# A Mamba block with top-2 experts on one core: one activation table set for exp and ln, and small VectorE steps rewritten

## The chip, the cores and the metric

One Trainium2 chip, one of its cores. The metric is device time in microseconds (us) of one launch. Engines: PE is the matrix engine (PEld its weight loads), DVE is VectorE, ACT is ScalarE, POOL is GpSimd, SP issues DMAs. A core's SBUF is its working memory, PSUM holds what PE writes, here eight banks of 128 partitions x 512 fp32.

## The reference, cut to what matters

```python
# x: (8, 1024, 512) fp32; one Mamba layer, then one layer of 8 experts, each behind a layer norm
xz = layernorm(x) @ in_proj_w.T            # split in x_ssm and z, 512 columns each
x_conv = silu(conv4(x_ssm) + conv_b)       # causal, four taps per channel
B, C, d = split(x_conv @ x_proj_w.T)       # 16, 16 and 1 columns
delta = softplus(d)
h = exp(delta * A[n]) * h + delta * B[n] * x_conv   # for each token, 512 channels x 16 states
y = (sum_n C[n] * h[n] + D * x_conv) * silu(z)
x = x + y @ out_proj_w.T
t = layernorm(x)
w, e = top2(softmax(t @ router_w.T + router_b))     # normalised to sum one
x = x + sum_k w[k] * (t @ expert_weights[e[k]])
```

## The kernel before, in words

The 8192 tokens are cut into 16 blocks of T = 512 (two make a sequence), and the 512 channels into C = 4 parts of 128. Iteration j of the outer loop (j = -1 to 18) does four things interleaved: the scan of block j, the preparation of block j+1 (norm, input projection, convolution, silu, the small projection, softplus), the closing of block j-1 (output projection, residual, second norm, router, weights, scatter of its rows to the experts), and a share of the tiles of earlier tokens that go through their expert, with their gathering and adding.

The scan sets the beat. An iteration has N * C = 64 places, one for each state n and channel part c. At a place ACT writes exp(A[n] * dt) to a PSUM bank (`decay`, L930), POOL has multiplied x_conv by the row B[n] for two parts at once (`u`, L786, 128x1024, four buffers of which a pair is made once the scans of the pair before last are done), DVE runs the recurrence with a scan instruction (L1094), PE transposes the state (L1265), and DVE adds it, times C[n], to the sum (`h_sum`, L1102; ACT for n = 0, L939). Only two or three of the eight banks hold decays, so ACT runs at most two or three scans ahead.

All other steps have a place written out by hand: tables (`PREP`, `POST`, `EXPERTS`, ...) give each a number from 0 to 66, and every engine walks the same sorted list in its own order, with semaphores between engines. An engine is in order: a step that waits holds what stands behind it.

The steps that the change and the prediction touch:

- `norm_stat` (L944 to 957, ACT): sum, mean, squares with accumulation, four times a block. At j = -1, place 4 to 16, it is the first thing the kernel computes, on rows that the first DMAs bring. `norm_rstd` (L767 to 776, POOL) turns a pair of them into factor and shift, `norm_apply` (L969) and `norm_evict` (L974) follow on ACT, with a transpose on PE between. The first input projection waits for all four.
- `silu_x` (L1002 to 1007, ACT, place 38.55): four silus of 128x512 on x_conv of block j+1. The x projection (L1306) waits for all four, then follow `dt_exp` (L1016 to 1023, ACT, place 43.88: Abs, Exp, Ln, the softplus), `dt_plus` (L1123) and `b_scale` on DVE, then the store of B and its broadcast reload by SP.
- `silu_z` (L1008 to 1011, ACT, place 63.2): one silu of 128x2048 over z of block j+1. Its result is read by POOL in `y_gate` (L805) of iteration j+2, places 6.25 to 11.23. Block 0 has its z and its silu at the start of iteration 0 (`FIRST_GATE`, L191, the silu at place 9).
- ACT holds one table set of functions at a time. In this kernel the compiler's pass puts a table load in front of each ACTIVATE whose function is not in the set then active: Silu, Exp and Ln each bring one. Copy, Square, Identity and Abs need none of their own.
- `gate_top` (L1159 to 1169, DVE, place 31.83): a cast of the experts' indices to fp32 (`top_lane`, L1162), then `below_top` (L1163) and `pick` (L1167), both tensor_tensor on SBUF tiles. `row_of` (L1174 to 1192) computes places in the experts' row buffer and ends with a cast.
- `new_group` (L1193 to 1230, DVE, place 6 of every second iteration): fourteen dependent operations on 128x8 to 128x128 that make the table of tiles. The first (L1204) masks an int32 tile with a constant, a tensor_scalar.

## Time and profile before

| | us |
|---|---|
| median of three runs | 2710.67 (2710.31 to 2716.07) |
| the profiled execution's own time | 2706.66 |
| its span, first to last instruction | 2704.8 |
| busy: PE, DVE, POOL, ACT | 2265.1, 2192.0, 1792.0, 1689.7 |
| ACT table loads | 97, each 1.283 |

The scans run from 68 to 2500 us; the steady state, in which all four strands run, lasts from about 600 to 2280 us, with iterations of 150 to 155 us. Behind 2500 us the last tiles of the experts and the last rows follow. A timeline row gives start, duration, engine, line, what is written and read, and in brackets how long the engine stood idle before it and who released it; "x2" is two instructions merged in a row. Busy time on an engine matters only where the chain that sets the end passes through it.

### The profile page before, as it was taken

The numbers are of one execution on the slowest core, as the hardware profiler recorded it, in microseconds if no ns is written. First come the engines' busy times: TensorE is split into PE (matmuls) and PEld (weight loads), VectorE is DVE, ScalarE is ACT, GpSimd is POOL, SyncE is SP. The second block draws the span as 40 slices with busy tenths as digits, with TensorE's granted clock in tenths as the row PEclk, the third lists the DMA queues.
The fourth block names the chain that finished last, engine by engine and source line by source line (L and its number), as shares of the span: only waits on it lengthen the run. The fifth ranks groups of instructions, "written<-read, shape, count | busy, mean of one in ns | idle before, by whom it ended". The sixth has DMA issues, their size and how long they took to land.

```text
span 2704.8 us, 34829 instructions
## 1 busy us (share of the span) xinstructions
PE 2265.1 (84%) x9510; PEld 1308.8 (48%) x9510; DVE 2192.0 (81%) x2888; ACT 1689.7 (62%) x3057; POOL 1792.0 (66%) x1354
## 2 busy tenths in 40 slices
PE   5667777798988888798988889798988889798986
PEld 2435443455545454455545455454545455455432
DVE  1798989899898989899898989989898989878200
ACT  4656575667676686667676676667676676555321
POOL 0556676657576776768686776768686776758351
PEclk9778788899999999999998999999999999999998
DMA  2773421324234454435444444435344353447785
GB/s 92 274 278 110 138 93 43 103 74 133 83 121 116 123 151 111 141 102 160 110 144 123 115 153 110 144 102 168 110 134 136 106 155 106 138 140 195 209 230 144
DMA packets 192572, 366.29 MB, mean 135 GB/s; under 512 B 22912, under 2 KB 22912, under 8 KB 192384
## 3 DMA queue, kind: packets, MB, share of 16 engines
q1 hardware_dynamic: 144272, 263.26, 30.3%
q0 software_dynamic: 28672, 67.13, 11.5%
q10 hardware_dynamic: 19440, 33.69, 3.4%
q8 instruction: 83, 1.36, 0.2%
q14 instruction: 105, 0.86, 0.1%
HBM read 212.73 MB, written 151.26 MB: 135 GB/s over the span
## 4 chain that ended last, share of the span: by engine, by line
PE 32%; DVE 17%; POOL 14%; issue 11%; ACT 5%; DMA 2%; SPq 0%; DVEq 0%; POOLq 0%; ACTq 0%
PE bank L1250 12%; PE bank L1254 11%; PE bank L1265 7%; DVE h L1094 7%; POOL u L786 7%; DVE acc L1102 6%; ACT bank L930 2%; POOL sz L810 2%; DVE xc L1115 2%; PE bank L1245 1%; ACT L930 1%; POOL x_out L884 1%; DVE top_lane L1162 1%; DMA xe<-row_scratch 1%; ACT L1023 1%
## 5 line engine op out<-in xcount | busy, mean ns | idle before, releaser
L786 POOL TENSOR_TENSOR u<-xc,b_ring 128x1024 f32<-128x1024 f32 x512 | 1232.9, 2428 | 605.7 <-DVE h L1094 477.0
L930 ACT ACTIVATE bank<-dt,neg_a 128x512 f32<-128x512 f32 x1024 | 698.0, 687 | 489.3 <-DVE h L1094 434.9
L1265 PE MATMUL bank<-ident,h 128*128 128x128 f32 x4096 | 631.4, 288 | 224.2 <-DVE h L1094 114.4
L1265 PEld LDWEIGHTS bank<-ident,h 128*128 128x128 f32 x4096 | 503.1, 148 | 541.3 <-issue 202.5
L1094 DVE TENSOR_TENSOR_SCAN h<-bank,h_last,u 128x512 f32<-128x512 f32 x512 | 653.4, 1278 | 105.7 <-ACT bank L930 75.2
L1094 DVE TENSOR_TENSOR_SCAN h<-bank,u 128x512 f32<-128x512 f32 x512 | 623.2, 1220 | 110.0 <-ACT bank L930 71.8
L1102 DVE SCALAR_TENSOR_TENSOR acc<-bank,ct,acc 128x512 f32<-128x512 f32 x960 | 699.1, 729 | 6.0 <-PE bank L1265 5.5
L1250 PE MATMUL bank<-w_exp,xeT 128*128 x764 | 375.3, 614 | 51.6 <-ACT xeT L1063 19.2
L1254 PE MATMUL bank<-w_exp,xeT 128*128 x764 | 361.0, 595 | 0.0
L1250 PE MATMUL bank<-xnT,w_in 128*128 128x512 f32 x512 | 257.0, 626 | 21.7 <-DVE acc L1102 19.0
L1254 PE MATMUL bank<-xnT,w_in 128*128 128x512 f32 x512 | 243.3, 598 | 0.0
L1254 PEld LDWEIGHTS bank<-w_exp,xeT 128*128 128x128 f32 x764 | 141.3, 192 | 153.7 <-issue 153.7
L1250 PEld LDWEIGHTS bank<-w_exp,xeT 128*128 128x128 f32 x764 | 133.1, 193 | 169.3 <-issue 168.9
L1115 DVE SCALAR_TENSOR_TENSOR xc<-bank,w_conv,xc 128x511 f32<-128x511 f32 (+2 forms) x192 | 141.1, 741 | 32.2 <-ACT edge L993 31.9
L1070 ACT ACTIVATE ye<-bank 128x512 f32<-128x512 f32 x165 | 96.4, 584 | 101.8 <-PE bank L1254 91.4
L884 POOL DMA_INDIRECT x_out<-result_scratch,rows_of x88 | 143.4, 1630 | 24.8 <-DMA x_out<-result_scratch,rows_of 11.0
L1063 ACT ACTIVATE xeT<-bank 128x512 f32<-128x512 f32 x191 | 110.7, 587 | 77.7 <-PE bank L1265 58.8
L1250 PEld LDWEIGHTS bank<-xnT,w_in 128*128 128x128 f32 x512 | 91.5, 199 | 106.9 <-issue 73.5
L1254 PEld LDWEIGHTS bank<-xnT,w_in 128*128 128x128 f32 x512 | 91.4, 193 | 81.9 <-issue 81.9
L1250 PE MATMUL bank<-w_out,sz 128*128 128x512 f32 x256 | 123.4, 605 | 3.1 <-POOL sz L810 3.1
L1265 PE MATMUL bank<-ident,xe 128*128 128x128 f32 x660 | 104.3, 282 | 24.4 <-DMA xe<-row_scratch 23.7
L1254 PE MATMUL bank<-w_out,sz 128*128 128x512 f32 x256 | 120.4, 592 | 0.0
(156 smaller groups left out, 2305.7 us busy)
## 6 DMA issues: line engine op xcount, KB each, us to landing
b_ring<-b_scratch SPq DMA_DIRECT2D x256, 256.0 KB, 3.7
xe<-row_scratch SPq DMA_DIRECT2D x165, 256.0 KB, 3.0
result_scratch<-ye SPq DMA_DIRECT2D x165, 256.0 KB, 2.8
row_scratch<-x_out ACTq DMA_DIRECT2D x32, 1024.0 KB, 5.6
x<-in_x SPq DMA_DIRECT2D x66, 256.0 KB, 4.6
x_scratch<-x SPq DMA_DIRECT2D x64, 256.0 KB, 2.1
xn<-in_x SPq DMA_DIRECT2D x62, 256.0 KB, 3.2
x_out<-x_scratch SPq DMA_DIRECT2D x44, 256.0 KB, 3.7
```

What stands on the lines that cost most here:

```text
L786: nc.gpsimd.tensor_tensor(out=u[:, at:at + 2, :], in0=xc[:, half, 2 * k:2 * k + 2, :], in1=b_ring[:, n % ROWS:n % ROWS + 1, :].to_broadcas ...
L810: nc.gpsimd.tensor_tensor(out=sz[:, 1 - half, c, :], in0=xc[:, 1 - half, c, :], in1=sz[:, 1 - half, c, :], op=ALU.mult).then_inc(y_gated, 1)
L884: nc.gpsimd.indirect_dma_start(x_out[:, q % 2, :], None, res_dram[g % 3][:, :], bass.IndirectOffsetOnAxis(ap=rows_of[g % 3][:, pos * Q + q ...
L930: nc.scalar.activation(decay_bank(j, n, c)[:], dt[:, half, :], ACT.Exp, scale=neg_a[:, c, n:n + 1]).then_inc(decay_ready, 1)
L1063: nc.scalar.activation(xeT[:, tile % 2], ps[:].rearrange("p (k t) -> p k t", k=C), ACT.Copy).then_inc(free, 1)
L1070: nc.scalar.activation(ye_of(tile), ps[:], ACT.Copy).then_inc(free, 1)
L1094: nc.vector.tensor_tensor_scan(out=h[:, n % 2, c, :], data0=decay_bank(j, n, c)[:], data1=u[:, g % UR, :], initial=first, op0=ALU.mult, op ...
L1102: nc.vector.scalar_tensor_tensor(out=acc[:, q, :], in0=hT_bank(k)[:], scalar=ct[:, ip, q, m:m + 1], in1=acc[:, q, :], op0=ALU.mult, op1=AL ...
L1115: nc.vector.scalar_tensor_tensor(out=xc[:, 1 - half, c, away:T], in0=ps[:, 0:T - away], scalar=w_conv[:, c, EDGE - away:TAPS - away], in1= ...
L1250: nc.tensor.matmul(ps, left(k), right(k), start=(k == 0), stop=False)
L1254: last = nc.tensor.matmul(ps, left(k), right(k), start=False, stop=(k == C - 1))
L1265: last = nc.tensor.transpose(ps[:, k * P:(k + 1) * P], tile(k), ident[:])
```

## The change

1. ACT's table loads are written by hand. `natural_log_exp_and_others`, a set with Exp and Ln, is loaded once at the start; `silu_x` loads `silu_and_others` ahead of its wait, and after the silus the exp and ln set is loaded again. There are then 35 loads.
2. `silu_z` leaves place 63.2. The silu of block j's z is done in iteration j right behind `silu_x`, between the same two loads; for the last block in iteration 15 at place 9, with two loads of its own. `FIRST_GATE` has no silu.
3. The statistics of the first block (j = -1) move from ACT to DVE: bn_stats, bn_aggr, and two small tensor_scalars for each 128x512 tile.
4. The cast at L1162 is gone: `pick` compares with the uint32 indices directly. The cast at L1192, and in `new_group` the mask, the cast, and three tensor_scalars, become tensor_tensor or scalar_tensor_tensor with a tile of constants (`whole_tiles`, `ones`, a tile of zeros, `row_limit`) as second tensor input. Three small memsets on POOL fill these at the start.

```diff
-    GATE_STEPS_OF_Z = ("z_project", "z_project_end", "z_evict", "silu_z")
+    GATE_STEPS_OF_Z = ("z_project", "z_project_end", "z_evict")
     def prepare_in(j):
+        if j == BLOCKS - 1:
+            return [(9, ("silu_z", 0))]
...
+        else:
+            steps += [(at, ("silu_z", 0)) for at in PREP["silu_x"]]
+            steps.sort(key=lambda x: (x[0], x[1][0].startswith("silu"), x[1][0]))
...
+            nc.scalar.preload_act_table_set("natural_log_exp_and_others")
...
                     elif s[0] == "norm_stat":
                         q = s[1]
                         if p == 0:
-                            act.wait_ge(first_loaded[q], 16)
...
+                            squared[0] += 1
+                            continue
...
                     elif s[0] == "silu_x":
+                        nc.scalar.preload_act_table_set("silu_and_others")
...
+                        if j < 0:
+                            nc.scalar.preload_act_table_set("natural_log_exp_and_others")
                     elif s[0] == "silu_z":
-                        of = j + s[2]
-                        wait_used(act, j, ("z_project", C - 1, s[2]))
-                        nc.scalar.activation(sz[:, of % 2], sz[:, of % 2], ACT.Silu).then_inc(sz_ready, 1)
+                        if j == BLOCKS - 1:
+                            nc.scalar.preload_act_table_set("silu_and_others")
+                        wait_used(act, max(j - 1, 0), ("z_project", C - 1, int(j > 0)))
+                        nc.scalar.activation(sz[:, half], sz[:, half], ACT.Silu).then_inc(sz_ready, 1)
+                        nc.scalar.preload_act_table_set("natural_log_exp_and_others")
...
+                    elif s[0] == "norm_stat" and p == 0:
+                        q = s[1]
+                        dve.wait_ge(first_loaded[q], 16)
+                        nc.vector.bn_stats(out=first_stat[:, q, :], in_=xn_of(p, q)).then_inc(first_half, 1)
+                        dve.wait_ge(first_half, q + 1)
+                        nc.vector.bn_aggr(out=first_mv[:, q, :], in_=first_stat[:, q, :]).then_inc(first_mv_ready, 1)
...
-                        nc.vector.tensor_copy(top_lane[:], top_at[:, :, 0:TOP]).then_inc(gate_step, 1)
...
-                                                in1=top_lane[:].rearrange("p q (k a) -> p q k a", a=1).to_broadcast([P, Q, TOP, E]),
+                                                in1=top_at[:, :, 0:TOP].rearrange("p q (k a) -> p q k a", a=1).to_broadcast([P, Q, TOP, E]),
...
-                        nc.vector.tensor_copy(row_at[:, tiles, :], row_f32[:, tiles, :]).then_inc(rows_ready, 1)
+                        nc.vector.tensor_tensor(out=row_at[:, tiles, :], in0=row_f32[:, tiles, :],
+                                                in1=mask_before[0][:, 0, :].rearrange("p (q k) -> p q k", q=Q), op=ALU.add).then_inc(rows_ready, 1)
...
-                        link(nc.vector.tensor_scalar(tiles_i[:], fill[:], -P, None, ALU.bitwise_and))
-                        link(nc.vector.tensor_copy(tiles_f[:], tiles_i[:]))
+                        link(nc.vector.tensor_tensor(out=tiles_i[:], in0=fill[:], in1=whole_tiles[:], op=ALU.bitwise_and))
+                        link(nc.vector.tensor_tensor(out=tiles_f[:], in0=tiles_i[:], in1=mask_before[0][:, 0, :], op=ALU.add))
```

## Rows read from the trace of the kernel before

**Rows 1.** Page of the profile, busy time of every engine.
```profile
PE 2265.1 (84%) x9510; PEld 1308.8 (48%) x9510; DVE 2192.0 (81%) x2888; ACT 1689.7 (62%) x3057; POOL 1792.0 (66%) x1354
```

**Rows 2.** Busy time by stage; columns: PE, PEld, DVE, ACT, POOL, clock, DMA.
```profile
600.00:2280.00 1680.00, 1487.92 (x6480) 864.84 (x6478) 1501.30 (x1965) 1147.82 (x2085) 1210.54 (x904) 0.98 0.43 126
...
2500.00:2705.00 205.00, 158.36 (x496) 79.07 (x494) 20.08 (x70) 51.49 (x100) 75.36 (x70) 0.91 0.72 195
```

**Rows 3.** Waits, 600 to 2280: waiting line <- releaser: us, times, longest.
```profile
DVE h L1094 <- ACT bank L930: 89.2, 105, 2.5
```

**Rows 4.** Groups of ACT by line: busy us, mean ns | idle before.
```profile
L930 ACT ACT_TABLE_LOAD x47 | 60.3, 1283 | 0.8
...
L1011 ACT ACTIVATE sz<-sz 128x2048 f32<-128x2048 f32 x16 | 30.6, 1911 | 0.2
...
L1007 ACT ACT_TABLE_LOAD x16 | 20.5, 1283 | 12.4 <-DVE xc L1122 12.2
L1023 ACT ACT_TABLE_LOAD x16 | 20.5, 1283 | 0.3
L1011 ACT ACT_TABLE_LOAD x16 | 20.5, 1283 | 0.3
...
L1021 ACT ACT_TABLE_LOAD x1 | 1.3, 1283 | 0.0
```

**Rows 5.** Timeline around dt_exp: start us, us, engine, line, [idle before].
```profile
1065.73 0.69 DVE L1127 SCALAR_TENSOR_TENSOR dt<-bank,sp 128x512 f32<-128x512 f32 x1 [1.31 <-issue]
...
1067.67 1.22 DVE L1094 TENSOR_TENSOR_SCAN h<-bank,u 128x512 f32<-128x512 f32 x1 [0.48 <-ACT bank L930]
```

**Rows 6.** Timeline around silu_x, one visit of each parity.
```profile
903.83 1.28 DVE L1094 TENSOR_TENSOR_SCAN h<-bank,h_last,u 128x512 f32<-128x512 f32 x1 [1.10 <-ACT bank L930]
...
910.15 1.28 DVE L1094 TENSOR_TENSOR_SCAN h<-bank,h_last,u 128x512 f32<-128x512 f32 x1 [0.48 <-POOL u L786]
...
1048.96 1.28 ACT L1007 ACT_TABLE_LOAD   x1 [0.55 <-DVE xc L1122]
```

**Rows 7.** Timeline around silu_z: block 0, then one of the steady state.
```profile
92.63 1.22 DVE L1094 TENSOR_TENSOR_SCAN h<-bank,u 128x512 f32<-128x512 f32 x1 [5.18 <-ACT bank L930]
...
1102.72 4.67 POOL L786 TENSOR_TENSOR u<-xc,b_ring 128x1024 f32<-128x1024 f32 x2
...
1105.60 1.28 DVE L1094 TENSOR_TENSOR_SCAN h<-bank,h_last,u 128x512 f32<-128x512 f32 x1 [1.64 <-ACT bank L930]
```

**Rows 8.** Timeline of the start, and one DVE group by line.
```profile
4.71 1.28 ACT L952 ACT_TABLE_LOAD   x1 [4.71 <-DMA xn<-in_x]
...
11.18 1.52 ACT L972 ACTIVATE xn<-xn,shift,rstd 128x512 f32<-128x512 f32 x2 [1.48 <-POOL shift L776]
...
22.65 3.75 PE L1250 MATMUL bank<-xnT,w_in 128*128 128x512 f32 x4 [0.73 <-issue]
...
L1149 DVE TENSOR_TENSOR x<-bank,x 128x512 f32<-128x512 f32 x64 | 44.1, 689 | 42.7 <-PE bank L1254 42.6
```

**Rows 9.** The two slow small operations of DVE by line, and one in the timeline.
```profile
L1162 DVE CAST top_lane<-top_at 128x8 f32<-128x8 uint32 x16 | 29.1, 1816 | 0.0
L1204 DVE TENSOR_SCALAR tiles_i<-fill 128x8 int32<-128x8 int32 x9 | 11.1, 1229 | 0.0
...
1032.95 2.35 POOL L786 TENSOR_TENSOR u<-xc,b_ring 128x1024 f32<-128x1024 f32 x1 [3.62 <-DVE h L1094]
1033.43 1.90 DVE L1162 CAST top_lane<-top_at 128x8 f32<-128x8 uint32 x1
```

**Rows 10.** DVE over SBUF alone beside small POOL work; two POOL lines, ns min/median/max.
```profile
1048.03 1.04 POOL L846 TENSOR_TENSOR recip<-prob_sum,minus_one 128x4 f32<-128x4 f32 x1 [0.85 <-DVE prob_sum L1173]
1048.71 0.17 DVE L1122 TENSOR_TENSOR xc<-xc,edge_sum 128x12 f32<-128x12 f32 x1
...
L851 POOL TENSOR_TENSOR top_prob<-top_prob,recip x16: 202/210/236, 297.4 to 2583.1; 128x8 f32<-128x8 f32 x16
...
L847 POOL TENSOR_TENSOR top_prob<-prob,recip x16: 196/202/203, 295.4 to 2581.1; 128x8 f32<-128x8 f32 x16
```

More of the change, by code:

```diff
@@ L107, in mamba_moe_kernel @@
         "silu_x": [38.55],
-        "silu_z": [63.2],
         "dt_project": [41.44],
@@ L188, in steps_in @@
                 for index, at in zip(INDEX.get(kind, [(i,) for i in range(len(places))]), places)]
-    GATE_STEPS_OF_Z = ("z_project", "z_project_end", "z_evict", "silu_z")
-    FIRST_GATE = [(0.2 + 2 * c, ("z_project" + end, c, 0)) for c in range(C) for end in ("", "_end")] + [(1.6 + 2 * c, ("z_evict", c, 0)) for c in range(C)] + [(9, ("silu_z", 0, 0))]
+    GATE_STEPS_OF_Z = ("z_project", "z_project_end", "z_evict")
+    FIRST_GATE = [(0.2 + 2 * c, ("z_project" + end, c, 0)) for c in range(C) for end in ("", "_end")] + [(1.6 + 2 * c, ("z_evict", c, 0)) for c in range(C)]
     def prepare_in(j):
+        if j == BLOCKS - 1:
+            return [(9, ("silu_z", 0))]
         if not -1 <= j <= BLOCKS - 2:
@@ L388, in mamba_moe_kernel @@
         total = sb("total", [P, Q])
+        first_stat = sb("first_stat", [P, Q, 6])
+        first_mv = sb("first_mv", [P, Q, 2])
         spread = sb("spread", [P, Q])
@@ L447, in mamba_moe_kernel @@
         tiles_i = sb("tiles_i", [P, E], i32)
+        whole_tiles = sb("whole_tiles", [P, E], i32)
         tiles_f = sb("tiles_f", [P, E])
@@ L488, in mamba_moe_kernel @@
         total_ready = sem("total_ready")
+        first_half = sem("first_half")
+        first_mv_ready = sem("first_mv_ready")
         stat_ready = sem("stat_ready")
@@ L745, in _ @@
             nc.gpsimd.memset(minus_one[:], -1.0).then_inc(const_step, 1)
+            for k in range(2):
+                nc.gpsimd.memset(row_limit[:, k:k + 1], float((k + 1) * REGION - P)).then_inc(const_step, 1)
+            nc.gpsimd.memset(whole_tiles[:], -P).then_inc(const_step, 1)
             nc.gpsimd.memset(mask_before[0][:, 0, :], 0.0).then_inc(const_step, 1)
@@ L1103, in steps_of @@
                                                        in1=acc[:, q, :], op0=ALU.mult, op1=ALU.add).then_inc(summed, 1)
+                    elif s[0] == "norm_stat" and p == 0:
[4 more added lines that the diff above has]
+                        nc.vector.bn_aggr(out=first_mv[:, q, :], in_=first_stat[:, q, :]).then_inc(first_mv_ready, 1)
+                        dve.wait_ge(first_mv_ready, q + 1)
+                        nc.vector.tensor_scalar(mean[:, q:q + 1], first_mv[:, q, 0:1], -1.0, None, ALU.mult).then_inc(mean_ready, 1)
+                        nc.vector.tensor_scalar(spread[:, q:q + 1], first_mv[:, q, 1:2], float(D), None, ALU.mult).then_inc(stat_ready, 1)
                     elif s[0] == "conv":
@@ L1216, in steps_of @@
                             done_tiles(dve, rows_stored, FIRST_TILE[g - 1])
-                        link(nc.vector.tensor_scalar(past[:, 0, :], tiles_to[:], tile_at[:, 0:1], None, ALU.is_le))
+                        link(nc.vector.scalar_tensor_tensor(out=past[:, 0, :], in0=tiles_to[:], scalar=tile_at[:, 0:1], in1=ones[:, 0:E],
+                                                            op0=ALU.is_le, op1=ALU.mult))
                         link(nc.vector.scalar_tensor_tensor(out=past[:, 1, :], in0=tiles_to[:], scalar=tile_at[:, 0:1], in1=tiles_f[:],
@@ L1220, in steps_of @@
                         link(nc.vector.tensor_reduce(passed[:], past[:], AX.X, ALU.add))
-                        link(nc.vector.tensor_scalar(tile_expert[g % 2][:], passed[:, 0:1], float(E - 1), None, ALU.min))
+                        link(nc.vector.scalar_tensor_tensor(out=tile_expert[g % 2][:], in0=passed[:, 0:1], scalar=float(E - 1), in1=ones[:, 0:1],
+                                                            op0=ALU.min, op1=ALU.mult))
                         link(nc.vector.scalar_tensor_tensor(out=row_f[:], in0=passed[:, 0:1], scalar=float(CAP), in1=passed[:, 1:2],
                                                             op0=ALU.mult, op1=ALU.subtract))
-                        nc.vector.tensor_scalar(tile_row[g % 2][:], row_f[:], tile_at[:, g % 2:g % 2 + 1], float((g % 2 + 1) * REGION - P),
-                                                ALU.add, ALU.min).then_inc(table_step, 1)
+                        nc.vector.scalar_tensor_tensor(out=tile_row[g % 2][:], in0=row_f[:], scalar=tile_at[:, g % 2:g % 2 + 1],
+                                                       in1=row_limit[:, g % 2:g % 2 + 1], op0=ALU.add, op1=ALU.min).then_inc(table_step, 1)
                         dve.wait_ge(table_step, base + TABLE_STEPS)
@@ L1235, in _ @@
         def _(pe):
-            pe.wait_ge(const_step, 14)
+            pe.wait_ge(const_step, 17)
             def take(j, key):
```

16 lines of the change are left out of this document (7 added, 9 removed).

## The prediction

> **What bounds the kernel now.** I read the busy times first [rows 1]: over the span DVE and PE are near each other, so no engine is the bound throughout. The table by stage says more [rows 2]. From 600 to 2280 us DVE is busy 1501 of 1680 us (89%), PE 89% too, ACT 68%, POOL 72%. Behind 2500 us DVE does 20 us of work in 205 and PE carries the end: what the change touches hardly lies there, so nothing is won or lost in it. Next the waits [rows 3]: of the some 179 us in which DVE stood still in the steady state, 89 went by on decays that ACT had not written yet. So there are two ways to win in the middle: take work off DVE, or take away what keeps ACT from its decays. ACT has idle time elsewhere; a table load costs only where the two or three decay banks run dry behind it. So I went through the timeline of DVE around each of the 97 loads and noted its gaps. All sums below are made against the profiled execution's own 2706.66 us (span 2704.8), which is 4.0 us under the median of the runs, 2710.67; the sum is then put under the median.
>
> **Table loads, in all.** 47 + 16 + 16 + 16 + 1 in the groups of ACT [rows 4], and the first one [rows 8], are 97; 35 remain, 62 x 1.283 = 79.5 us of ACT go. Most of it is cover already: what counts is DVE's gaps, by place.
>
> **dt_exp (the gain I am surest of).** Per block two loads go, one ahead of Ln and one ahead of the next decay. DVE waits 1.31 us in front of `dt_plus` and 0.48 in front of the scan after it [rows 5]. With Ln 1.28 us earlier and the decay 2.57 us earlier both gaps go but for hundredths. The pattern is the same in twelve steady visits (1.73 to 1.94 us each, 21.3 in all) and weaker in the three before (2.0 in all): -23.3 us. POOL is next: behind this place it has its u, two scatters and a gather in a row, and it waits for DVE again a few places on, so it can catch up. I take the whole; the other end, with POOL taking back what it had not itself waited for, is -10.
>
> **silu_x with silu_z behind it.** ACT's block there is load, four silus, load. The silu of z adds 1.91 [rows 4]. Against that the first load now stands ahead of the wait for the convolution's edge, so that the 0.55 us that ACT idles there in every second visit [rows 6] are used. The next decay comes 1.36 us later in six of the twelve steady visits and 1.9 in the other six, and DVE already waits for it now (1.10 us in one parity [rows 6], 1.31 in the other), so nothing covers the addition. Two or three scans further on DVE is held by POOL's u today (0.48 us [rows 6]; 0.31 in the other parity), and that wait is absorbed: about +1.05 and +1.2 us, 13.5 over twelve. In the first three visits, two of which idle over 4 us ahead of the load, I get +2.2 together. Sum +15.7; not below +8 (half covered), and not above 15 x 1.91 = +28.7.
>
> **silu_z gone from place 63.2.** This looked like the larger half of the gain and is not. DVE waits 1.64 us there for a decay [rows 7], but the u that the same scan reads is made at 1102.72 as the first of two in 4.67 us, so it is there at 1105.06, and the scan starts at 1105.60: only about 0.5 of the 1.64 comes back, then POOL, with two scatters ahead of that u, is the last. In the other parity the gap is 1.05 and u ends 0.1 ahead of the scan: nothing comes back. Over the last ten visits that is five times 0.5 and five times 0.07, 2.9 us; over the first five 1.6, 0, 1.6, 0.5 and 1.6. Sum -8.2 (ends: -3, and -18.8 if POOL moves up with the rest). Block 0 is a case by itself: the silu at place 9 of iteration 0 holds ACT 4.47 us, and DVE waits 5.18 [rows 7]: -4.4. In iteration 15 the same block of 4.47 us comes in anew at place 9, where ACT has no block to prepare: +1.6, the wait of the other visits. z is read two iterations after its projection, so nobody waits for the later silu: `y_gate` finds it done by half an iteration.
>
> **The start.** The four statistics run on ACT, in two pairs, the second behind the first one's normalisation; the projection starts at 22.65 [rows 8]. On DVE each tile is one pass over 128x512 and three tiny dependent operations. No row shows bn_stats; the nearest is a pass over 128x512 fp32 of 0.69 us [rows 8], and I take 1.25 us for a tile. Data is there at 4.71 [rows 8]. The first pair is done at about 7.2, factors from POOL at 8.5, applied at 8.55 instead of 11.18 [rows 8]; the second pair is done at 9.7 and goes through behind it, and the projection starts near 15.2: -7.4 us. If bn_stats takes twice a pass, the second pair ends 2.8 us later and -4.6 is left. Everything up to the first scan is one chain, so this goes through in full. On the same chain stand the loads ahead of Exp and Ln in the first softplus, 2 x 1.28 [rows 4]: -2.6. Together -10.0 (ends -7 and -11).
>
> **The small DVE operations.** Here is the choice on which the number hangs. The cast at L1162 takes 1.82 us in the mean for eight numbers a partition, the mask at L1204 1.23 [rows 9]. The timeline says why: the cast begins at 1033.43 while POOL's u runs from 1032.95 to 1035.30, and ends at 1035.33. It is no cost of casting, it is a wait for POOL's end; fifteen of the sixteen look so, and the mask is long or short by how much of a u is left. The other casts and tensor_scalars take 0.15 to 0.23, as no long POOL operation runs beside them, and rewriting them brings nothing. So the question is whether what now stands in that place waits too: `below_top`, `pick`, and the mask as a tensor_tensor, all with two inputs in SBUF. No row has such an operation beside a u; all heavy DVE work has one input in PSUM. For its running free: the edge's addition, two SBUF inputs, runs in 0.17 us inside a POOL power of 1.04 us [rows 10], seven times, and the products at L1187 do the same. But that POOL operation reads eight numbers and computes for the rest of its time. Against it: the POOL product at L851 has the shape of L847, and its longest is 236 ns against 203 [rows 10]; the long ones are those beside which L1187 runs. So DVE operations with two SBUF inputs and POOL do get in each other's way while POOL reads, and a u reads throughout. I take this side: the wait passes from the cast to `below_top`, and from the mask to its new form, and what goes is the tail of an operation, 0.1 us a time, -2 us in all.
> The Trainium skill (SBUF — State Buffer, "SBUF: two separate sides") has the pair of ports that VectorE and GpSimd share as a lock held for a whole instruction, asked for by a DVE operation in a two-port mode, or by one with two SBUF inputs against a GpSimd operation that reads SBUF. By that rule the new forms wait as the old ones do and this part brings nothing; without its second half it brings 36 us. The power at L846 reads SBUF and doesn't hold the edge's addition, so "for the whole instruction" is not what this trace shows.
>
> **Sum.** -23.3 + 15.7 - 8.2 - 4.4 + 1.6 - 10.0 - 2 = -30.6. 2710.67 - 30.6 = 2680.
>
> **The rivals.**
> 1. The two-input forms run free. The cast falls away whole, 29.1 us, and the masks shrink from 11.1 to 9 x 0.16 = 1.4 [rows 9]: 38.8, less 0.5 that lies in the end stage and the 2 already counted, 36 more. All of it is DVE time in stretches where DVE is full, and POOL is idle afterwards, waiting for a scan. 2680 - 36 = 2644.
> 2. Little comes back: POOL, with its scatters and gathers between the u's just there, takes the dt gain down to -10, silu_z gives -3, and silu_x costs the 28.7 that it can. Then -10 + 28.7 - 3 - 4.4 + 1.6 - 10 - 1 = +1.9, 2712. Against it: in the dt visit POOL itself waits for DVE right after.
> 3. Slower by one mechanism: the merged visit keeps ACT from its decays 1.91 us longer in one piece, and the empty banks don't refill before `dt_exp` comes five places later. It then costs all of 28.7 us and a second wait of about 1 us at each of the fifteen, since ACT writes the decays one by one behind DVE: 28.7 + 15 = 43.7 against 46.3 of all other terms is about even; with the dt gain also cut to -10 it is +10.7, 2721. It decides from where silu_x costs more than 46.3 / 15 = 3.1 us a block.
> 4. The change doesn't do what it says: if the compiler's own loads stayed beside the written ones, 97 + 35 would stand. The dt term and the 2.6 of the start fall away, and each visit of silu_x pays a load twice, 15 x 1.28 = 19: -7.4 - 8.2 - 4.4 - 2 + 15.7 + 1.6 + 19 = +14.3, 2725.
>
> **How the numbers follow.** Forecast (2664 to 2697): 0.58. Rival 1 (2632 to 2660): 0.29. Rival 2: 0.06. Rival 3: 0.05. Rival 4: 0.02. The range is to hold 0.8: the forecast's case and the greater part of rival 1, 2638 to 2697. The forecast's own range is 2664 to 2697. A difference of 0.2% (5.4 us) is about what a measurement of this kernel can tell from none. Faster: 0.58 + 0.29 and a third of rival 2, 0.89; within: 0.04; slower, rivals 3 and 4: 0.07.
>
> **What would show it.** Table loads: 35 in place of 97, none at the softplus. DVE's gap at `dt_plus` near zero; at the scan behind silu_x 2.5 to 3 us where it was 1.1 to 1.3; at the turn of the iteration a gap under 1.2 us, put down to POOL's u. The projection at 14 to 17 us. Decisive for the number: the duration of `below_top`. At 1.9 us, ending with a u, the forecast holds; at 0.18 rival 1 does. Wrong would be the forecast if POOL's share of waiting for DVE fell to nothing (rival 2), or if a second gap on decays stood between silu_x and `dt_plus` (rival 3).

## The result, and the profile after

The changed kernel takes **2693.66 us** (median of four, 2690.27 to 2697.11); the runs of the kernel before beside them have 2710.49. The ratio is 0.9935, with a 95% interval of 0.9915 to 0.9955: faster by 17 us, between 12 and 23. The forecast was 2680, 31 us faster. The sign and the range held, and the size was missed by almost half.

The profiled execution of the changed kernel took 2697.11 us (span 2695.0). It is the slowest of its four, while the profiled execution of the kernel before, at 2706.66, is faster than every other execution of that kernel on record. So the two traces differ by 9.6 us only. I use them for places and the medians for sizes.

Busy times, then the windows, in the columns of [rows 1] and [rows 2]:

```profile
PE 2283.4 (85%) x9510; PEld 1327.0 (49%) x9510; DVE 2183.6 (81%) x2888; ACT 1600.8 (59%) x2975; POOL 1791.5 (66%) x1357
```

```profile
600.00:2280.00 1680.00, 1492.80 (x6452) 872.39 (x6451) 1488.15 (x1950) 1088.52 (x2039) 1208.37 (x907) 0.97 0.43 126
```

ACT lost 89 us of work. DVE lost 8, and in the middle it is less busy than before, 1488 for 1501: it waits more. Its waits on decays, [rows 3] before, grew from 89.2 to 112.9 us. Part of that was forecast, the longer gap behind `silu_x`; the rest wasn't:

```profile
DVE h L1112 <- ACT bank L943: 112.9, 104, 2.9
```

The groups of ACT and DVE by line, for [rows 4] and [rows 9]: 35 loads are left (the two groups here, and three single ones), none at the softplus, each as long as before. `below_top` has the duration that the cast had.

```profile
L1016 ACT ACT_TABLE_LOAD x16 | 20.5, 1283 | 0.3
L1029 ACT ACT_TABLE_LOAD x16 | 20.5, 1283 | 0.3
L924 ACT ACT_TABLE_LOAD x1 | 1.3, 1283 | 4.6 <-issue 4.6
...
L1189 DVE TENSOR_TENSOR below_top<-top_logit 128x32 f32<-128x32 f32 x16 | 29.0, 1814 | 0.0
L1230 DVE TENSOR_TENSOR tiles_i<-fill,whole_tiles 128x8 int32<-128x8 int32 x9 | 4.4, 491 | 0.0
```

The start in the timeline, for [rows 8]: bn_stats takes 0.69 us, the factors are applied at 7.68 (11.18 before), the projection starts at 14.67 (22.65).

```profile
3.91 0.69 DVE L1125 BATCH_NORM_STATS2 first_stat<-xn 128x6 f32<-128x512 f32 x1 [2.51 <-DMA xn<-in_x]
...
7.68 1.52 ACT L985 ACTIVATE xn<-xn,shift,rstd 128x512 f32<-128x512 f32 x2 [1.79 <-POOL shift L788]
...
14.67 3.75 PE L1278 MATMUL bank<-xnT,w_in 128*128 128x512 f32 x4 [0.73 <-issue]
```

DVE's timeline in iteration 6, from `silu_x` to place 46, for [rows 5] and [rows 6]:

```profile
1039.49 1.22 DVE L1112 TENSOR_TENSOR_SCAN h<-bank,u 128x512 f32<-128x512 f32 x1 [2.59 <-ACT bank L943]
...
1049.27 0.69 DVE L1154 SCALAR_TENSOR_TENSOR dt<-bank,sp 128x512 f32<-128x512 f32 x1 [0.60 <-issue]
...
1050.65 1.20 DVE L1112 TENSOR_TENSOR_SCAN h<-bank,u 128x512 f32<-128x512 f32 x1
...
1055.62 1.22 DVE L1112 TENSOR_TENSOR_SCAN h<-bank,u 128x512 f32<-128x512 f32 x1 [1.14 <-ACT bank L943]
```

The gap behind `silu_x` is 2.59 us, as forecast. The gap at `dt_plus` halved instead of closing, that at the next scan is gone. The wait in the last row is new: before, the scan at this place waited 0.12 us, too little for the timeline to show. ACT's timeline at the same time, and then PE's, show why:

```profile
1047.25 0.60 ACT L1037 ACTIVATE sp<-bank 128x512 f32<-128x512 f32 x1 [0.49 <-PE bank L1343]
...
1051.89 0.69 ACT L943 ACTIVATE bank<-dt,neg_a 128x512 f32<-128x512 f32 x1 [2.14 <-DVE h L1112]
...
1052.61 0.58 ACT L1081 ACTIVATE xeT<-bank 128x512 f32<-128x512 f32 x1
1054.41 0.60 ACT L1081 ACTIVATE xeT<-bank 128x512 f32<-128x512 f32 x1 [1.22 <-PE bank L1282]
1054.90 1.29 ACT L943 ACTIVATE bank<-dt,neg_a 128x512 f32<-128x512 f32 x2
```

```profile
1051.99 0.60 PE L1293 MATMUL bank<-ident,xe 128*128 128x128 f32 x4
1052.43 1.88 PE L1282 MATMUL bank<-w_exp,xeT 128*128 x4
```

ACT is now early, but behind a decay it has two `rows_evict` (L1081, place 45.98), copies of transposed sorted rows into one of the two buffers of `xeT`. The step waits for the transposes and (L1080) for the expert's product of two tiles ago, which reads the buffer that it is about to overwrite. The transposes for the second copy are done at 1052.59 (`ident,xe`); the product (`w_exp,xeT`) ends at 1054.31, and the copy starts at 1054.41. So ACT, being in order, stands 1.22 us for that product, with the next decay behind it. In the kernel before the loads held ACT back until the product was done (it ends at 1069.61), and neither copy waited:

```profile
1067.73 1.88 PE L1254 MATMUL bank<-w_exp,xeT 128*128 x4
...
1069.65 1.06 ACT L1063 ACTIVATE xeT<-bank 128x512 f32<-128x512 f32 x2
1070.91 1.30 ACT L930 ACTIVATE bank<-dt,neg_a 128x512 f32<-128x512 f32 x2 [0.19 <-DVE h L1094]
```

The 0.60 us left at `dt_plus` come by way of PE too: ACT stands 0.49 us for the projection of dt (L1343), the first of its rows above. The kernel before has no such wait from iteration 5 on; here it is 0.31 to 0.51 us in each.

**A ledger by place.** From DVE's timeline I took the starts of all 1024 scans in both traces and subtracted them scan by scan. The first scan is 11.6 us earlier (67.97 to 56.37), the first of iteration 5 is 18.7 earlier, that of iteration 15 only 12.2: the kernel gains in its first third and then loses some 0.6 us an iteration. Split by place, for iterations 4 to 14, trace against trace (us, below zero is a gain):

| place | what lies there | changed | tables alone | unmerged |
|---|---|---|---|---|
| 0 to 10 | y_T | +4.3 | +6.0 | +2.5 |
| 30 to 34 | gate_top | -1.5 | 0.0 | -1.5 |
| 38 to 43 | silu_x | +10.5 | -0.2 | -0.1 |
| 43 to 45 | dt_exp, dt_plus | -15.3 | -19.5 | -19.4 |
| 45 to 50 | two rows_evict | +10.6 | +10.9 | +10.8 |
| 56 to 64 | silu_z, turn | -3.2 | -3.0 | -1.6 |

(Two of the columns are runs of the next section, against the same trace of before.)

### The profile page after: what moved, and what is told of

It is laid out like the page before. It is cut to its first block, busy times and chain, and to the rows that moved or that the text cites. A ratio compares the mean times of both kernels' runs of the same rounds, so it can differ in the third digit from the quotient of the medians.

```text
span 2695.0 us, 34748 instructions
## 1 busy us (share of the span) xinstructions
PE 2283.4 (85%) x9510; PEld 1327.0 (49%) x9510; DVE 2183.6 (81%) x2888; ACT 1600.8 (59%) x2975; POOL 1791.5 (66%) x1357
## 4 chain that ended last, share of the span: by engine, by line
PE 38%; DVE 14%; issue 13%; POOL 10%; ACT 4%; DMA 2%; SPq 1%; DVEq 0%; POOLq 0%; ACTq 0%
PE bank L1278 14%; PE bank L1282 13%; PE bank L1293 8%; DVE h L1112 6%; DVE acc L1120 6%; POOL u L798 5%; POOL sz L822 1%; ACT bank L943 1%; DVE xc L1142 1%; PE bank L1273 1%; DMA result_scratch<-ye 1%; DMA xe<-row_scratch 1%; PE bank L1355 1%; ACT xc L1021 1%; POOL row_scratch L883 1%
## 5 line engine op out<-in xcount | busy, mean ns | idle before, releaser
L1293 PE MATMUL bank<-ident,h 128*128 128x128 f32 x4096 | 640.8, 291 | 237.5 <-DVE h L1112 128.8
L1293 PEld LDWEIGHTS bank<-ident,h 128*128 128x128 f32 x4096 | 510.1, 150 | 558.1 <-issue 209.5
L1081 ACT ACTIVATE xeT<-bank 128x512 f32<-128x512 f32 x191 | 112.0, 587 | 86.8 <-PE bank L1293 57.1
```

What stands on the lines that cost most here:

```text
L1081: nc.scalar.activation(xeT[:, tile % 2], ps[:].rearrange("p (k t) -> p k t", k=C), ACT.Copy).then_inc(free, 1)
L1293: last = nc.tensor.transpose(ps[:, k * P:(k + 1) * P], tile(k), ident[:])
```

## The experiments

Theory A: the gain behind `dt_exp` arises as forecast, and some 1 us an iteration is given back at place 46, where ACT stands at an eviction for PE (the expectations say for its transposes; by the rows above it is the expert's product). Theory B: the longer `silu_x` visit is what costs, by itself or through what it pushes. Theory C: PE's clock or PE's load as a whole takes it, wherever ACT stands. The expectations name their theories anew for each run.

**x1_tables.** The kernel before with the loads by hand and nothing else:

```diff
+            nc.scalar.preload_act_table_set("natural_log_exp_and_others")
...
                     elif s[0] == "silu_x":
+                        nc.scalar.preload_act_table_set("silu_and_others")
...
+                        nc.scalar.preload_act_table_set("natural_log_exp_and_others")
                     elif s[0] == "silu_z":
...
+                        nc.scalar.preload_act_table_set("silu_and_others")
...
+                        nc.scalar.preload_act_table_set("natural_log_exp_and_others")
```

> The kernel before with the written table loads alone: Exp and Ln share one set, silu of z stays at place 63.2 of its own iteration with two loads of its own, the start and the small DVE operations are as before. 65 table loads are expected, all of 1283 ns. My forecast gave this part -23.3 us in the dt visits, -2.6 at the start and -4.4 to nothing in the silu visits, which it leaves. Theory A (the dt gain is real where it arises, but about two thirds of it are given back at place 46, because ACT's two evictions of sorted rows there wait for PE): by the steady iterations of the changed kernel, -15.3 in the dt gaps and +10.6 given back in eleven of them; here -26 us if the give-back belongs to the later silu visit, -10 us (2700) if it belongs to the earlier decays. Theory B (nothing is given back when silu_x isn't lengthened): -24 to -27 us (2685).

Measured 2692.14 against 2712.44, ratio 0.9926 (0.9911 to 0.9941): 20 us. The ledger (table above) has -19.5 at the dt places in eleven iterations, to the tenth what the forecast gave them, and +10.9 behind. The return is there although `silu_x` isn't lengthened, so it belongs to the earlier decays. This one part is worth about as much as the whole change (the intervals overlap). The expectation had only 10 us for this case: it let two thirds of the gain go back, where it is about 1 us a visit, and it had nothing for the turn of the iteration.

There the ledger has -3.0 at places 56 to 64 with z's silu left where it was, as much as the changed kernel's -3.2. The rows of the kernel before and then of x1_tables at the end of iteration 6 show what did it. The compiler's load stood in front of the decay, behind a small copy that waits for DVE; written by hand it stands ahead of that copy and fills the wait, and the scan behind it waits for POOL's u here. So it was the load's place that gained, and not the silu's absence.

```profile
1103.36 0.21 ACT L943 ACTIVATE h_last<-h 128x4 f32<-128x4 f32 x1 [0.88 <-DVE h L1094]
1103.58 1.28 ACT L930 ACT_TABLE_LOAD   x1
...
1094.18 1.28 ACT L1016 ACT_TABLE_LOAD   x1
1095.48 0.21 ACT L944 ACTIVATE h_last<-h 128x4 f32<-128x4 f32 x1
```

**x2_start.** The first statistics on DVE alone.

```diff
                             act.wait_ge(first_loaded[q], 16)
-                        else:
+                            squared[0] += 1
+                            continue
...
+                    elif s[0] == "norm_stat" and p == 0:
+                        nc.vector.bn_stats(out=first_stat[:, q, :], in_=xn_of(p, q)).then_inc(first_half, 1)
```

> The kernel before with the first block's statistics on DVE alone (bn_stats and bn_aggr), all else as before. Forecast: the projection starts near 15 us in place of 22.65, and the whole run is 7.4 us shorter (2703), since everything up to the first scan is one chain. In the changed kernel the first scan came 11.6 us earlier with the two loads of the first softplus gone as well (2.6), so 9 us could be left here (2701.5). Rival: the iterations are bound by something that doesn't begin at the start (weights or gate work in the first block), and less than 4 us of it are seen at the end.

2703.42, ratio 0.9970 (0.9955 to 0.9984): 8 us by the ratio. The first scan came 8.0 us earlier, with the projection at 15.79. What is won ahead of the first scan does reach the end, by the medians. In its trace, the slowest of its six executions, it is lost again: +8.4 at places 0 to 10 of iterations 4 to 14, of which more below.

**x3_unmerge.** The changed kernel with `silu_z` back at place 63.2.

```diff
+        "silu_z": [63.2],
...
-        if j == BLOCKS - 1:
-            return [(9, ("silu_z", 0))]
...
-        else:
-            steps += [(at, ("silu_z", 0)) for at in PREP["silu_x"]]
```

> The changed kernel with silu of z put back at place 63.2 of its own iteration, with two loads of its own; 65 loads. It leaves table sharing, start and small operations as changed. Forecast's terms: silu_x +15.7 goes away, -8.2 and -4.4 of place 63.2 come back as losses, and +1.6 of iteration 15 goes: -4.7 us against the changed kernel, so 2689. Theory A (the later silu_x visit also pushes the give-back at place 46): up to 10 us faster than the changed kernel, near 2684. Theory B (the merge is what it is forecast, the give-back belongs to the dt loads): 2689 or a little over. Rival: the visit at 63.2 costs more than its gaps showed, and the run is slower than 2694.

2683.30, ratio 0.9891 (0.9870 to 0.9913), 10.4 us under the changed kernel by the medians. That is the number which its expectation gave to its theory A, but not for that theory's reason, since the return at place 46 stays (+10.8). Taking the merge out gives 10.6 us back at places 38 to 43 and, which I had not priced, 4.1 at 43 to 45; it costs 3.9 in iteration 0 and 1.6 at the turn, 1.1 of these in a single visit. So the merge, 4.7 us by the forecast's terms, cost 10, and the give-back isn't its doing. DVE's row at `dt_plus` has no gap in this kernel, where the changed one has 0.60; the wait at place 46 is the same, 1.14:

```profile
1049.67 0.69 DVE L1149 SCALAR_TENSOR_TENSOR dt<-bank,sp 128x512 f32<-128x512 f32 x1
```

**x4_casts_back.** The changed kernel with the casts and the mask as before.

```diff
+                        nc.vector.tensor_copy(top_lane[:], top_at[:, :, 0:TOP]).then_inc(gate_step, 1)
...
+                        nc.vector.tensor_copy(row_at[:, tiles, :], row_f32[:, tiles, :]).then_inc(rows_ready, 1)
...
+                        link(nc.vector.tensor_scalar(tiles_i[:], fill[:], -P, None, ALU.bitwise_and))
+                        link(nc.vector.tensor_copy(tiles_f[:], tiles_i[:]))
```

> The changed kernel with the three casts of the gate and the mask as a tensor_scalar put back (the small DVE operations as before the change); all else as changed. Forecast's theory (the wait for POOL's u only passes from the cast to the operation behind it): -2 us came from this part, so it is within 2 us of the changed kernel, the cast takes 1.8 us again in the mean and below_top 0.16 to 0.2. Rival (the two-input operations got something else, the masks at 0.5 us in place of 1.23 being a real saving): the run is 6 to 7 us slower than the changed kernel.

2694.66, ratio 0.9943 (0.9927 to 0.9959), 1 us from the changed kernel. The wait is back on the cast:

```profile
L1190 DVE CAST top_lane<-top_at 128x8 f32<-128x8 uint32 x16 | 28.9, 1808 | 0.0
...
L1191 DVE TENSOR_TENSOR below_top<-top_logit 128x32 f32<-128x32 f32 x16 | 3.0, 186 | 0.0
```

The ledger has +1.6 at places 30 to 34 for it. What else differs lies at places 0 to 30 (+6.3, and -2.9), which move from trace to trace. The mask in its old form takes 795 ns here, and in x3_unmerge its new form takes 832 (491 in the changed kernel): its length goes by what is left of a u, not by its form.

**x5_evict.** The changed kernel with the two evictions moved behind the decays.

```diff
-        "rows_evict": [10.85, 15.16, 21.04, 24.76, 30.65, 35.09, 36.81, 45.98, 45.98, 53.32, 64.79, 68.14],
+        "rows_evict": [10.85, 15.16, 21.04, 24.76, 30.65, 35.09, 36.81, 47.5, 47.6, 53.32, 64.79, 68.14],
```

> The changed kernel with two of ACT's evictions of sorted rows moved from place 45.98 to 47.5 and 47.6, behind the decays of that stretch; nothing else. Theory A (the gain behind dt_exp is given back because ACT, which works in order, stands at these evictions for PE's transposes while DVE waits for the decay behind them, 1.14 us at place 46): the gap at place 46 falls below 0.2 us in most iterations, and the run is 8 to 12 us shorter (2684). Theory B (PE as a whole is late in this stretch, and the decays are not what decides): the wait moves a few places on, to the transposes that DVE's or PE's later work needs, and the time stays within 3 us of the changed kernel.

2686.78, ratio 0.9912 (0.9899 to 0.9926), 6.9 us under the changed kernel, a little less than expected. In the ledger places 45 to 50 give back 6.0 us of the 10.6 and no other place moves by over 1.2. The wait of 1.0 us in each iteration from 3 on is replaced by two that cost 0.2 each. ACT's rows in iteration 6: the decay no longer stands behind PE, and the two evictions find their buffers free.

```profile
1049.56 0.69 ACT L943 ACTIVATE bank<-dt,neg_a 128x512 f32<-128x512 f32 x1 [1.29 <-DVE h L1112]
1050.19 1.07 ACT L1081 ACTIVATE xeT<-bank 128x512 f32<-128x512 f32 x2
```

**x10_before_evict.** The same edit on the kernel before, as the control.

> The kernel before with the two evictions of sorted rows moved from place 45.98 to 47.5 and 47.6, as in x5_evict; nothing else. Theory A (ACT's standing there became a wait of DVE only through the earlier dt_exp): nothing is won here, within 3 us of the kernel before, and there may be a loss of 0.2 us an iteration. Rival (the place was bad all along): 6 to 7 us are won as in x5_evict.

2716.77 against 2712.41, ratio 1.0022 (1.0011 to 1.0033): slower by 6 us, more than the 0.2 us an iteration that theory A allowed, and on the other side from the rival. The ledger has +4.7 at places 45 to 50, 0.4 an iteration. The eviction's place was right as long as the load ahead of the decay held ACT back; only the earlier softplus made it wrong. That settles A for this term. A third buffer of `xeT` would have tested the product's part in it by itself; no run has one.

**x6_gate.** The changed kernel with `gate_top` a quarter of a place later.

```diff
-        "gate_top": [31.83],
+        "gate_top": [32.1],
```

> The changed kernel with the step of the gate's top-lane compare (below_top) moved a quarter place later, 31.83 to 32.1, so that the POOL product u that runs beside it is nearly over when it is issued; the same work. Theory A (the 1.8 us of below_top is a wait for the end of POOL's u, and DVE is the bound of that stretch): its mean falls to 0.2 to 0.5 us, and 16 times about 1.3 us, 20 us, are won (2674), or some 10 us if POOL or PE is next. Theory B (the duration belongs to the operation): still 1.8 us in the mean and no gain.

2671.35, ratio 0.9854 (0.9835 to 0.9874), 22 us under the changed kernel. Against the changed kernel the ledger has -19.2 at places 30 to 34 and nothing taken back at 34 to 64; 6.7 more stand at places 0 to 10. In the changed kernel `below_top` begins 0.5 us into a u and ends with it; here it begins as a u ends.

```profile
1171.99 2.36 POOL L798 TENSOR_TENSOR u<-xc,b_ring 128x1024 f32<-128x1024 f32 x1 [3.75 <-DVE h L1112]
...
1172.47 1.93 DVE L1189 TENSOR_TENSOR below_top<-top_logit 128x32 f32<-128x32 f32 x1
```

And in x6_gate, by line and in the timeline:

```profile
L1189 DVE TENSOR_TENSOR below_top<-top_logit 128x32 f32<-128x32 f32 x16 | 2.9, 181 | 0.0
```

```profile
1006.68 2.36 POOL L798 TENSOR_TENSOR u<-xc,b_ring 128x1024 f32<-128x1024 f32 x1 [3.61 <-DVE h L1112]
1008.94 0.18 DVE L1189 TENSOR_TENSOR below_top<-top_logit 128x32 f32<-128x32 f32 x1
```

So the time that part 4 of the change looked for was there, 1.6 us a block. It went with the moment of the operation, not with its form.

**x9_port.** The disputed cost by itself, in a kernel of its own.

> A small kernel that copies x to the output and computes nothing of the reference. Beside that DVE makes seven small operations (a cast, a tensor_scalar, a product of two SBUF tensors, a scalar_tensor_tensor of two, a sum of eight, a product of PSUM and SBUF, and an addition of two SBUF tensors of 128x512), each about 0.7 us after the start of one of three POOL operations: a product of 128x1024 as u is, a memset of 128x2048 that reads nothing, and a power of 128x4; four times each. Theory A (a DVE operation of whatever form with all its inputs in SBUF waits for a POOL operation that reads SBUF, and one with an input in PSUM doesn't): beside the product the first five and the last last until it ends, 1 us and more over their own time, the one with PSUM 0.2 us; beside the memset and the power all keep their own time, 0.1 to 0.2 us and 0.7. Rival B (what counts is only that POOL is at work): they last as long beside the memset as beside the product. Rival C (only casts and tensor_scalars wait; below_top has its 1.8 us from elsewhere): the forms with two inputs keep their own time beside the product.

It ran once, with four repetitions of each pair, which came out the same to 0.07 us. Duration of the DVE operation in ns, started about 0.55 us into the POOL operation:

| DVE operation, 128x8 | beside the product (reads SBUF, 2.34 us) | beside the memset (only writes, 1.80 us) | beside the power (1.01 us) |
|---|---|---|---|
| cast | 1810 | 1260 | 170 |
| tensor_scalar | 1810 | 1260 | 170 |
| two SBUF inputs | 1810 | 170 | 170 |
| scalar_tensor_tensor, two SBUF inputs | 1810 | 230 | 230 |
| sum of eight | 160 | 160 | 160 |
| one input in PSUM | 170 | 170 | 170 |

```profile
14.51 2.34 POOL L51 TENSOR_TENSOR xu<-xa,xb 128x1024 f32<-128x1024 f32 x1 [0.34 <-DVE mark L68]
15.07 1.81 DVE L78 TENSOR_TENSOR t_two<-s 128x8 f32<-128x8 f32 x1
...
20.43 0.16 DVE L82 TENSOR_REDUCE t_red<-s 128x1 f32<-128x8 f32 x1
...
25.09 0.68 DVE L86 TENSOR_TENSOR full<-w 128x512 f32<-128x512 f32 x1
25.25 2.72 POOL L51 TENSOR_TENSOR xu<-xa,xb 128x1024 f32<-128x1024 f32 x1 [0.34 <-DVE mark L68]
...
28.29 1.80 POOL L53 MEMSET wide<- 128x2048 f32 x1 [0.32 <-DVE mark L68]
28.86 1.26 DVE L74 CAST t_cast<-s 128x8 int32<-128x8 f32 x1
...
33.11 0.17 DVE L78 TENSOR_TENSOR t_two<-s 128x8 f32<-128x8 f32 x1
```

Every 1.81 and 1.26 ends 0.02 to 0.04 us behind the POOL operation. Rival C falls: two inputs wait for a u like the cast. So does rival B, for the two-input forms. Theory A holds for them and for PSUM, and fails twice: the sum of eight never waits, and the cast and the tensor_scalar wait beside a memset too. The addition of 128x512 shows the other direction only, since it began 0.16 us ahead: it kept its 0.68, and POOL's product took 2.72 us in place of 2.34. Behind the same addition the power took 1.38 in place of 1.01, and the memset its 1.80 as ever:

```profile
51.28 1.38 POOL L55 TENSOR_TENSOR root<-four,power 128x4 f32<-128x4 f32 x1 [0.34 <-DVE mark L68]
```

The Trainium skill (SBUF — State Buffer, "SBUF: two separate sides") says that a DVE operation in a two-port mode and any GpSimd operation exclude each other, one with two SBUF inputs only a GpSimd operation that reads SBUF, and that whichever comes first keeps the ports for its whole instruction. The product and the memset columns agree with that. The power column doesn't: it lasts 1.01 us and holds nobody half a microsecond in, though it was itself held at its start.

**x8_um_gate** and **x11_um_gate_evict.** The edits of x3, x6, and then x5 together.

> The changed kernel with silu of z back at place 63.2 with its own loads and the gate's compare moved from 31.83 to 32.1. If both add up: the gain of the first (4.7 by the forecast's terms, 10 at most) and of the second (20) together, near 2667. Rival (both gains lie in the same iterations ahead of the same next bound, PE): not more than the larger of the two alone, 2674.

> The changed kernel with silu of z back at place 63.2, the gate's compare at 32.1, and the two evictions at 47.5 and 47.6. The three gains lie at different places (38 to 45, 30 to 34, 45 to 50) and each was left whole beside the others so far: 2659 - 7 = 2652. Rival (PE, busy 90% of the steady state, takes it back): 2657 or more.

2659.29 (ratio 0.9807, 0.9793 to 0.9820) and 2653.24 (0.9787, 0.9774 to 0.9800). The first is 34 us under the changed kernel, a little more than 10.4 + 22.3 of the two alone; the evictions add 6 (-6.3 at places 45 to 50 in the ledger). The gains add up and no common bound takes them, which speaks against theory C as far as PE's load goes. x11_um_gate_evict, **2653 us, 2.1% under the kernel before**, is the fastest version that I found.

**x7_warm** and **x12_fill.** Two attempts on PE's clock. In the changed kernel the sixteen transposes of a y_T group run at either of two paces, 1.94 or some 3.6 us, at the two clock levels of 2.4 and 1.2 GHz. By line the kernel before, then the changed one, and last the changed kernel's timeline in iteration 6 with the window of its row, where the granted clock is 0.50 of the full one:

```profile
L1327 PE MATMUL bank<-ident,acc 128*128 128x128 f32 x256 | 39.2, 318 | 16.6 <-DVE acc L1102 16.6
```

```profile
L1355 PE MATMUL bank<-ident,acc 128*128 128x128 f32 x256 | 50.6, 379 | 14.8 <-DVE acc L1120 14.8
```

```profile
1098.57 3.65 PE L1355 MATMUL bank<-ident,acc 128*128 128x128 f32 x16 [1.27 <-DVE acc L1120]
...
1102.33 0.69 ACT L952 ACTIVATE acc<-bank,ct 128x512 f32<-128x512 f32 x1 [4.88 <-PE bank L1355]
...
1098.57:1102.22 3.65, 3.64 (x16) 3.24 (x16) 2.54 (x3) 0.00 (x0) 1.65 (x2) 0.50 0.00 1
```

It is no accident of the profiled run: the mean granted clock of the kernel before was 0.940 to 0.947 in 38 runs beside the experiments, 0.944 at the median; that of x1_tables was 0.937 to 0.939 in each of its five, that of the changed kernel 0.933 to 0.940.

The traces on record give the price of a slow group. Take the time from the first to the eleventh scan of each iteration (places 0 to 10) in the twelve traces of this kernel's versions other than x7_warm. In the even iterations 4 to 14, where a sequence begins, it is 19.8 to 20.7 us in the 37 visits with all of y_T at the higher level and 21.1 to 23.6 us in the 35 with some of it at the lower: 1.9 us more by the medians, without an overlap. In the odd ones it is 25.6 us by the median either way, so there a slow group costs nothing. The kernel before has one slow visit of these six in its trace and the changed one three, which is the +4.3 of the ledger; x2_start, whose softplus is as before, has four, and its +8.4. Which visits fall thus differs between traces, and not only with the softplus.

The edit of x7_warm, and that of x12_fill on top of x11_um_gate_evict:

```diff
                     elif s[0] == "y_T":
...
+                        if c == 0 and j < BLOCKS:
+                            for i in range(3):
+                                transposes(ps, lambda k: ident[:])
```

```diff
                     if s[0] == "h_T":
...
+                        if q == 0:
+                            if m == N - 1:
+                                for a in range(2):
+                                    transposes(hT_bank(k), lambda b: ident[:])
+                            pe.wait_ge(scanned, (i * N + m + 1) * C)
```

> The changed kernel with twelve more transposes of a constant ahead of each block's first y_T group, into the same bank, which is written over after; they stand ahead of PE's wait for the last sum. Theory (in iterations 6 and 10 the transposes of y ran at the lower granted clock, 3.6 us for a group in place of 1.9, and each cost 1.7 us more than before): all y_T groups are near 1.9 us and the run is about 3 us shorter, if the added transposes lie in idle time. Rival (the clock there is set by more than the engine's pause just before it, or the transposes of y aren't on the path): no change within 3 us, or slower by the added work, 16 times 1 us.

> The kernel of x11_um_gate_evict with eight more transposes of a constant for PE ahead of each block's last pair of transposes of h, in the time in which PE waits 1.2 to 2.1 us for the last scans; written over after. Theory (the clock granted at the following y_T fell in more iterations than in the kernel before because PE's wait there grew, and the drop costs 1.7 us each): the y_T groups are at 1.94 us in nearly all iterations, the mean clock is 0.945 and over in place of 0.94, and the run is 3 to 8 us shorter than x11_um_gate_evict. Rival (the fill is as much in the way as it helps): the clock rises and the time is the same or up to 5 us longer.

x7_warm: 2699.27, ratio 0.9956 (0.9942 to 0.9969), 5.6 us over the changed kernel. The y_T groups did run at the higher level (granted clock 1.00 from 1102.20 to 1104.00), and the mean clock was 0.942 to 0.947. But the added transposes ran at the lower one nearly throughout (0.54 from 1099.60 to 1102.20), 220 ns each, and took 2.6 us in a pause of 1.3:

```profile
1098.07 1.76 PE L1293 MATMUL bank<-ident,h 128*128 128x128 f32 x8 [3.27 <-DVE h L1112]
1099.62 2.64 PE L1293 MATMUL bank<-ident 128*128 128x128 f32 x12
1102.10 1.91 PE L1358 MATMUL bank<-ident,acc 128*128 128x128 f32 x16
```

x12_fill: 2657.15, ratio 0.9790 (0.9777 to 0.9803), 4 us over x11_um_gate_evict by the medians and not to be told from it by the intervals. The clock didn't rise (0.938 to 0.942). I had aimed it wrongly: in iteration 8 the fill lies at 1377.99, where PE had no pause, and the wait of 1.37 us that it was meant for ends at 1386.41, unfilled.

So a slow visit costs some 2 us, read from traces side by side. What makes a visit slow stays open: the lower mean clock comes with the earlier softplus, and no run raised it without adding work.

## Why the prediction was right, and where it failed

- **What bounds it, table loads, the start:** held. 35 loads of 1283 ns; the first scan is 11.6 us earlier for -10 forecast, 8.0 of it from the statistics (x2_start; 7.4 forecast). bn_stats costs what a pass costs.
- **dt_exp:** the gaps closed as worked out, -19.5 in eleven iterations for 19.5 forecast (x1_tables). The step that failed is the one behind it: "POOL is next ... it can catch up. I take the whole". POOL did catch up. What was late next was ACT itself, by way of PE: two evictions stand in ACT's order two places on, and as long as the loads delayed ACT the expert's product that frees their buffer was always done. About 1 us came back in each of twelve iterations, 3 to 14: +11.6 that are not in the sum. I had asked who waits for DVE and not what stands next in the queue of the engine that I freed.
- **silu_x with silu_z:** the mechanism and the place held (2.59 us where 2.5 to 3 was said; in the twelve visits 3 to 14 the ledger has +12.1 at places 38 to 43 for 13.5 forecast, in the first three -2.6 for +2.2). What the term had wrong is that nothing follows. The lateness lasts to `dt_exp` by way of PE's projection, 0.4 to 0.6 us of the gap stay there, and that is 4.1 more. This is rival 3's second gap, at some 0.4 us a visit in place of 1. The two misses nearly cancel, 13.6 measured for 15.7, and that is luck.
- **silu_z gone from place 63.2:** the size is near, 6.7 us at the turn over iterations 0 to 14 for 8.2, and the reason was wrong. x1_tables has 5.9 of them with the silu left in place; it is the load written ahead of the small copy that gives them. So the silu's move brought little but the 4.4 of iteration 0, and the merge cost 10 us (x3_unmerge) for 4.7 in the sum.
- **The small DVE operations:** held, and with them the choice on which the number hung. Rival 1, at 2644, would have needed the two-input forms to run beside a u. They don't (x4_casts_back, x9_port): -1.5 us for -2 forecast.
- **Rivals 2 and 4:** the first named the right size of return, 13 us of the dt gain, and the wrong engine. The compiler's loads didn't stay.
- **PE's clock:** in no term and no rival. The mean clock is lower by its median in all versions with the earlier softplus but x7_warm. In the two traces it is +4.3 us; how much of that is the change's own isn't shown.

The sum with what the ledger shows: -30.6 + 11.6 for the return + 4.1 for the second gap - 6.2 for `silu_x` at its own places - 1.6 for the start + 1.5 for the turn = -21.2. The last scan comes 10.5 us earlier in the trace. Of the 10.7 between, 4.3 are the slow visits. Another 1.7 are missing at block 0's z (2.7 at places 0 to 10 of the first four iterations, for 4.4), and 0.9 from the small operations (1.1 for 2). The last 3.9 lie at places 10 to 30 of the first four iterations, as in x1_tables and x3_unmerge, and no run explains them. By the medians it is 17 us, with an interval 11 us wide, so that the two executions which the traces show lie nearer to each other than the kernels do. The time stayed in the range of 2664 to 2697, near its upper end: the return alone, which no term held, took more than a third of the gain.

## What to carry to other kernels

A gain on an in-order engine goes as far as the next step in its own queue that needs another engine: before counting it, read that queue on for two or three steps and ask for each whether its input would be there so much earlier. When a shared wait shows up as a long duration of a tiny operation, look for what runs beside it, and move the operation in time before rewriting it: a quarter of a place was worth 22 us where new forms were worth 1.5. Merging two visits that share a table saves loads on an engine with time to spare and lengthens its longest absence; here, where the buffers didn't cover that absence, it cost 10 us. A load written right behind its function, ahead of the next wait, gave the gain that the merge was meant for.

## What the runs showed of the hardware that I had not expected

- A cast or a tensor_scalar of eight numbers a partition waits for a POOL memset too (1260 ns), a two-input operation doesn't (170 ns), and a sum of eight numbers waits for neither (160 ns). Beside a power of 128x4 nobody waits, though it lasts 1.01 us.
- In the other direction a product as large as a u, 2.34 us alone, took 2.72 when DVE's addition of two SBUF tensors had begun 0.16 us ahead of it; the power took 1.38 for 1.01, the memset no longer (1.80).
- Twelve transposes ahead of y_T ran at 220 ns each behind a pause of PE of 3.27 us and eight others, at a granted clock of 0.54, and the sixteen after them at some 120, at 1.00. The mean clock then was that of the kernel before (0.942 to 0.947), and the time no better.
- A slow y_T group cost 1.9 us in the even iterations and nothing in the odd ones (twelve traces).
